# Order of loads in a loop over attention heads, and a rearranged first head

## The diff under test

SyncE issues the load of the next query weights ahead of that of the value weights, in the loop and in the first head, and loads the mask earlier. In the first head, the roundings and subtractions of `cT` go by halves of 512 columns and stand after the small steps of the query projection, ScalarE's order is rearranged, and the filler matmuls (`keep_warm`) are placed anew. The identity matrix has its own semaphore. In the rounding of the normalised rows (`copy_nT`, five places), ScalarE makes the high part in place of VectorE, and the multiplication by the weights goes by halves.

```diff
@@ SyncE
             load(qk_sb[:, QW:QKW], qk[0, :, QW:QKW], L["qk"])
+            load(mask8[:].rearrange("p b s -> p (b s)"), mask.to_broadcast([P, B * S2]), L["mask"])
             load(cT[:, 0], ctxT[:, 0], L["cT0"])
-            load(mask8[:].rearrange("p b s -> p (b s)"), mask.to_broadcast([P, B * S2]), L["mask"])
             load(cT[:, 1], ctxT[:, 1], L["cT1"])
             load(cx[:, 0], ctx[:, 0], L["cx0"])
+
+            sp.wait_ge(qp_ready, 1)
+            load(qk_sb[:], qk[1], L["qk"])
             load(cx[:, 1], ctx[:, 1], L["cx1"])
             load(vo_sb[:], vo[0], L["vo"])
-
-            sp.wait_ge(qp_ready, 1)
-            load(qk_sb[:], qk[1], L["qk"])
...
             with sp.Fori(1, XKV - 1) as j:
+                sp.wait_ge(qp_ready, j + 1)
+                load(qk_sb[:], qk[bass.ds(j + 1, 1)].rearrange("a p n -> p (a n)"), L["qk"])
                 sp.wait_ge(LO["vo"], j)
                 load(vo_sb[:], vo[bass.ds(j, 1)].rearrange("a p n -> p (a n)"), L["vo"])
-                sp.wait_ge(qp_ready, j + 1)
-                load(qk_sb[:], qk[bass.ds(j + 1, 1)].rearrange("a p n -> p (a n)"), L["qk"])
@@ GpSimd
-            nc.gpsimd.memset(ident[:], 0.0).then_inc(s_pool, 1)
+            nc.gpsimd.memset(ident[:], 0.0).then_inc(s_ident, 1)
+            pool.wait_ge(s_ident, 1)
+            nc.gpsimd.affine_select(out=ident[:], in_=ident[:], compare_op=ALU.not_equal, fill=1.0, base=0,
+                                    pattern=[[-1, P]], channel_multiplier=1).then_inc(s_ident, 1)
...
-            select(ident[:], ALU.not_equal, 1.0, 0, [[-1, P]], 1).then_inc(s_const, 1)
@@ TensorE
             def x_score(j, b):
                 for n in range(2):
+                    if isinstance(j, int) and j == 0:
+                        pe.wait_ge(LO["cT"], b * 2 + n + 1)
...
-                if not prev:
-                    pe.wait_ge(LO["cT"], 1)
                 x_score(j, 0)
                 if prev:
                     pe.wait_ge(coT_copied, j * 2 - 1)
                     x_coT(j - 1, 1)
-                else:
-                    pe.wait_ge(LO["cT"], 3)
                 x_score(j, 1)
                 if prev:
                     x_value(j - 1)
+                else:
+                    keep_warm(2, PS[:, 7, :])
+                    x_probT(j, 0)
                 if nxt:
                     pe.wait_ge(s_max, j * 2 + 1)
                     x_q(j + 1)
-                if not prev:
-                    keep_warm(3, PS[:, 7, :])
-                x_probT(j, 0)
                 if prev:
+                    x_probT(j, 0)
                     x_out(j - 1)
...
-            pe.wait_ge(s_const, 4)
-            keep_warm(3, PS[:, 5, :])
+            pe.wait_ge(s_ident, 2)
+            keep_warm(10, PS[:, 5, :])
             to_features(PS[:, 6, :], nrm, norm_ready, 1)
-
-            mm(ACC, ident[:], xt[:], start=True, stop=False, skip_group_check=True)
+            keep_warm(4, PS[:, 5, :])
             x_q(0)
             keep_warm(3, PS[:, 5, :])
             x_qT(0)
-            keep_warm(4, PS[:, 5, :])
+            mm(ACC, ident[:], xt[:], start=True, stop=False, skip_group_check=True)
             x_qproj(0)
-            keep_warm(6, PS[:, 5, :])
+            keep_warm(5, PS[:, 5, :])
             x_head(0, False, True)
@@ ScalarE
+            def nT_high(n, half, width, src):
+                if n == 1:
+                    act.wait_ge(nT_made, 1)
+                else:
+                    act.wait_ge(nT_full, 2 * n - 3 + half)
+                k = slice(half * 2, half * 2 + width)
+                nc.scalar.copy(nTh[:, k], src[:, k]).then_inc(H["nT"], 1)
...
-            act.wait_ge(L["cT0"], 16)
-            nc.scalar.copy(cTh[:, 0], cT[:, 0]).then_inc(H["cT"], 1)
+            nT_high(1, 0, 4, PS[:, 6, :].rearrange("p (k t) -> p k t", k=KD))
+
+            def cT_high(b, n):
+                if n == 0:
+                    act.wait_ge(L[f"cT{b}"], 16)
+                part = slice(n * 512, (n + 1) * 512)
+                nc.scalar.copy(cTh[:, b, :, part], cT[:, b, :, part]).then_inc(H["cT"], 1)
+
             x_copies(0, 0)
             x_copies(0, 1)
-            act.wait_ge(L["cT1"], 16)
-            nc.scalar.copy(cTh[:, 1, 0], cT[:, 1, 0]).then_inc(H["cT"], 1)
+            cT_high(0, 0)
             x_copies(0, 2)
-            nc.scalar.copy(cTh[:, 1, 1], cT[:, 1, 1]).then_inc(H["cT"], 1)
+            cT_high(0, 1)
+            cT_high(1, 0)
+            cT_high(1, 1)
             act.wait_ge(L["cx0"], 16)
             nc.scalar.copy(cxh[:, 0], cx[:, 0]).then_inc(H["cx"], 1)
             qk_high(1)
+            x_exp(0, 0)
             act.wait_ge(L["cx1"], 16)
             nc.scalar.copy(cxh[:, 1, 0:4], cx[:, 1, 0:4]).then_inc(H["cx"], 1)
-            x_exp(0, 0)
+            x_pT_high(0, 0)
+            x_copies(1, 0)
+            x_exp(0, 1)
             nc.scalar.copy(cxh[:, 1, 4:8], cx[:, 1, 4:8]).then_inc(H["cx"], 1)
-            x_copies(1, 0)
-            x_pT_high(0, 0)
-            x_exp(0, 1)
             x_copies(1, 1)
...
+            nT_high(2, 0, 2, nT)
+            nT_high(2, 1, 2, nT)
             in_high(7)
@@ VectorE
+                halves = [slice(0, 2), slice(2, 4)]
                 if v is not None:
-                    V.tensor_tensor(nT[:], src, vec[:, v:v + KD].rearrange("p (k o) -> p k o", o=1).to_broadcast([P, KD, T]),
-                                    ALU.mult).then_inc(nT_full, 1)
-                    dve.wait_ge(nT_full, n - 1)
+                    for half, k in enumerate(halves):
+                        w = vec[:, v + half * 2:v + half * 2 + 2].rearrange("p (k o) -> p k o", o=1)
+                        V.tensor_tensor(nT[:, k], src[:, k], w.to_broadcast([P, 2, T]), ALU.mult).then_inc(nT_full, 1)
+                    dve.wait_ge(nT_full, 2 * n - 2)
                     src = nT
-                for half in range(2):
-                    k = slice(half * 2, half * 2 + 2)
-                    V.tensor_copy(nTh[:, k], src[:, k]).then_inc(nT_ready, 1)
-                    dve.wait_ge(nT_ready, 4 * n - 3 + 2 * half)
-                    V.tensor_tensor(nTl[:, k], src[:, k], nTh[:, k].bitcast(F32), ALU.subtract).then_inc(nT_ready, 1)
+                for half, k in enumerate(halves):
+                    dve.wait_ge(H["nT"], 1 if n == 1 else 2 * n - 2 + half)
+                    V.tensor_tensor(nTl[:, k], src[:, k], nTh[:, k].bitcast(F32), ALU.subtract).then_inc(nT_ready, 2)
...
-            cT_low(0)
-            x_qT(0)
-
             dve.wait_ge(L["mask"], 16)
             settled(V.tensor_scalar(madd, mask8, -MASKED, MASKED, ALU.mult, ALU.add))
+            x_qT(0)
+            cT_low(0, 0)
             x_qp_(0)
-            cT_low(1)
-            cT_low(2)
+            cT_low(0, 1)
+            cT_low(1, 0)
+            cT_low(1, 1)
             x_head(0, False, True)
```

More of the change, by code:

```diff
@@ L251, in build @@
         lo_ready = sem("lo_ready")
-        H = {n: sem("hi_" + n) for n in ("q0", "qk", "vo", "cT", "cx", "qT", "qp", "pT", "coT", "oT", "hT", "aT", "kT", "in",
+        H = {n: sem("hi_" + n) for n in ("q0", "nT", "qk", "vo", "cT", "cx", "qT", "qp", "pT", "coT", "oT", "hT", "aT", "kT", "in",
                                          "v", "aq", "ap")}
@@ L256, in build @@
         s_const = sem("s_const")
+        s_ident = sem("s_ident")
         s_pool = sem("s_pool")
@@ L389, in _ @@
             nc.gpsimd.memset(epsc[:, 2:3], MIX_EPS * LN_EPS).then_inc(s_pool, 1)
-            pool.wait_ge(s_pool, 8)
+            pool.wait_ge(s_pool, 7)
             def select(m, cmp, fill, base, pattern, mul):
@@ L402, in _ @@
             select(amask[:], ALU.is_ge, MASKED, 0, [[-1, P]], 1).then_inc(s_pool, 1)
-            pool.wait_ge(s_pool, 10)
+            pool.wait_ge(s_pool, 9)
             select(tri[:, S:T], ALU.is_ge, 0.0, -S, [[0, S]], 1).then_inc(s_const, 1)
@@ L605, in _ @@
             keep_warm(4, PS[:, 1, :])
-            pe.wait_ge(nT_full, 1)
+            pe.wait_ge(nT_full, 2)
             pe.wait_ge(L["vec"], 16)
@@ L706, in _ @@
             keep_warm(2, PS[:, 1, :])
-            pe.wait_ge(nT_full, 2)
+            pe.wait_ge(nT_full, 4)
             for k in range(KD):
@@ L876, in _ @@
             mm(ACC, ident[:], mid[:], start=False, stop=False, skip_group_check=True)
-            pe.wait_ge(nT_full, 4)
+            pe.wait_ge(nT_full, 8)
             for k in range(KD):
@@ L1006, in _ @@
             nc.scalar.preload_act_table_set("natural_log_exp_and_others")
-            act.wait_ge(s_pool, 8)
+            act.wait_ge(s_pool, 7)
             root(1, rs[:, 0:1], moments[:, 1:2], bias=epsc[:, 1:2])
@@ L1091, in m_exp @@
                        ACT.Exp).then_inc(M["decay"], 1)
-            act.wait_ge(s_const, 4)
+            act.wait_ge(s_const, 3)
             for g, (rows_, c0, c1, bank) in enumerate(CONV):
@@ L1119, in _ @@
             root(4, rs[:, 2:3], ms[:, 0:1], bias=epsc[:, 0:1])
+            nT_high(3, 0, 2, nT)
+            nT_high(3, 1, 2, nT)
```

(12 more changed lines are left out.)

## The computation

```python
q = (text_hidden @ Wq)      # 16 heads of 128
k = (vision_tokens @ Wk)    # 8 heads of 128, each repeated twice
v = (vision_tokens @ Wv)
scores = jnp.where(mask, einsum('bhtd,bhsd->bhts', q, k) / scale, -inf)
attn = softmax(scores, axis=-1)
out = einsum('bhts,bhsd->bhtd', attn, v)
return out.transpose(0, 2, 1, 3).reshape(B, T_text, -1) @ Wo
...
x = x + _L0_xattn_ref(_layernorm(x), ctx_1024, mask, ...)   # 2 x 64 tokens, 2 x 1024 context tokens
x = x + _L0_attn_ref(_layernorm(x), ...)                    # Mamba mixer and 8-expert layer
x = x + _L0_ffn_ref(_layernorm(x), ...)                     # attention and 32-expert layer
```

## Where the time went without the edit

| what | value |
|---|---|
| median of 3 runs | 695.85 us (693.2 to 696.18) |
| the profiled execution's own time | 695.71 us |
| its span | 694.0 us |
| TensorE matmul busy | 645.1 us (93%) |
| VectorE busy | 531.2 us (77%) |
| ScalarE busy | 430.1 us (62%) |
| load of qk_sb, share of the chain that ended last | 5% |
| mean granted TensorE clock | 0.975 |

### Profiler output for the unedited kernel

How to read it: one execution, slowest core, us unless ns; L and a number is a source line. 1 busy time by engine, 2 the same in 40 slices (tenths; PEclk the granted TensorE clock), 3 DMA queues, 4 the chain that set the end, 5 groups by cost and what they waited for, 6 DMA issues and landing times.

```text
span 694.0 us, 9727 instructions
## 1 busy us (share of the span) xinstructions
PE 645.1 (93%) x3368; PEld 533.5 (77%) x3368; DVE 531.2 (77%) x751; ACT 430.1 (62%) x552; POOL 30.2 (4%) x38
## 2 busy tenths in 40 slices
PE   6879778877999999999999999899999999999997
PEld 5768767866988768888888888787776678888886
DVE  5543544535458989999999998798766699999996
ACT  5533433433474829888888887736535578888884
POOL 2600000000053000000000000000000000000000
PEclk9999889999899999999999999999999999999999
DMA  8822022012117618999999999763663499999990
GB/s 321 341 77 76 0 76 76 3 73 76 38 62 304 242 62 331 354 354 357 361 358 350 352 354 357 281 243 122 241 213 100 175 322 339 378 363 361 367 362 33
DMA packets 26085, 160.52 MB, mean 231 GB/s; under 512 B 3024, under 2 KB 3280, under 8 KB 10064
## 3 DMA queue, kind: packets, MB, share of 16 engines
q1 hardware_dynamic: 26064, 160.24, 62.1%
HBM read 159.97 MB, written 0.26 MB: 231 GB/s over the span
## 4 chain that ended last, share of the span: by engine, by line
PE 71%; DVE 11%; DMA 6%; ACT 6%; issue 5%; SPq 1%; ACTq 0%; DVEq 0%
PE PS L429 20%; PE PS L431 19%; PE PS L430 19%; DMA qk_sb<-in_qk 5%; PE PS L845 4%; DVE ring_low L1288 3%; PE PS L500 2%; PE PS L748 2%; PE PS L450 2%; DVE vol L1288 1%; ACT qkh L968 1%; ACT voh L974 1%; ACT high L944 1%; PE PS L696 1%; DMA cT<-in_ctxT 1%
## 5 line engine op out<-in xcount | busy, mean ns | idle before, releaser
L1288 DVE TENSOR_TENSOR ring_low<-ring,high 128x2048 fp32r<-128x2048 f32 (+1 forms) x142 | 286.6, 2020 | 3.8 <-ACT high L944 3.7
L944 ACT CAST high<-ring 128x2048 fp32r<-128x2048 f32 (+1 forms) x140 | 238.3, 1708 | 6.2 <-PE PS L431 6.2
L429 PE MATMUL PS<-high,nTl 128*128 128x512 f32 x316 | 131.1, 415 | 1.5 <-DVE ring_low L1288 1.1
L431 PE MATMUL PS<-ring_low,nTh 128*128 128x512 f32 x316 | 124.0, 392 | 0.0
L430 PE MATMUL PS<-high,nTh 128*128 128x512 f32 x316 | 123.6, 391 | 0.0
L429 PE MATMUL PS<-high,hTl 128*128 128x512 f32 x188 | 73.4, 390 | 1.9 <-DVE hTl L1288 1.9
L431 PE MATMUL PS<-ring_low,hTh 128*128 128x512 f32 x188 | 73.4, 390 | 0.0
L430 PE MATMUL PS<-high,hTh 128*128 128x512 f32 x188 | 73.1, 389 | 0.0
L429 PEld LDWEIGHTS PS<-high,nTl 128*128 128x128 f32 x316 | 59.4, 188 | 13.7 <-DVE ring_low L1288 1.8
L431 PEld LDWEIGHTS PS<-ring_low,nTh 128*128 128x128 f32 x316 | 59.3, 188 | 13.2
L430 PEld LDWEIGHTS PS<-high,nTh 128*128 128x128 f32 x316 | 59.6, 189 | 11.2 <-issue 0.7
(11 more groups left out here) (281 smaller groups left out, 1086.7 us busy)
## 6 DMA issues: line engine op xcount, KB each, us to landing
ring<-in_w SPq DMA_DIRECT2D x64, 1024.0 KB, 4.8
ring<-in_gu SPq DMA_DIRECT2D x33, 1024.0 KB, 7.2
ring<-in_dn SPq DMA_DIRECT2D x33, 512.0 KB, 7.1
ring<-in_wq SPq DMA_DIRECT2D x8, 1024.0 KB, 4.8
ring<-in_wo SPq DMA_DIRECT2D x8, 1024.0 KB, 4.9
vo_sb<-in_vo SPq DMA_DIRECT2D x8, 640.0 KB, 3.9
qk_sb<-in_qk SPq DMA_DIRECT2D x7, 640.0 KB, 4.9
ring<-in_in_w SPq DMA_DIRECT2D x4, 1024.0 KB, 12.4
```

The source lines that it names most:

```text
L429: mm(dst, sl, mh, start=start, stop=False, **kw)
L431: return mm(dst, sh, ml, start=False, stop=stop, **kw)
L944: nc.scalar.copy(high[:, c % HIGHS, 0:n], ring[:, c % SLOTS, 0:n]).then_inc(hi_ready, 1)
L1288: return V.tensor_tensor(dst, src, hi.bitcast(F32), ALU.subtract)
```

## A guess before measuring

The prediction took the head loop to be bound by a ring of work through the next head's query-weight load. Loop 31 us, first head 3 and norms 1 sum to 35: 695.85 - 35 = 661 us, range 652 to 670.

## Timing with the edit

Run time went down by 6.1%.

The changed kernel took 652.6 us (median of 4 runs, 651.14 to 653.68) where the kernel before took 695.1 us in the same comparison. The ratio is 0.939, with a 95% interval of 0.9361 to 0.9419, so about 42 us were gained; the profiled executions differ by 694.0 - 649.4 = 44.6 us of span.

A forecast was written before the change was run, and what follows sets the result against it.

The forecast's parts named there:

- The main cause: Head loop: the next head's query load, issued behind the wait for low value weights, delays coTl, for which TensorE waits.
- the loop's term: Head loop: issuing the query load first gains 5.1 us for each of six loads, 31 us in all.
- The wait: Head loop: query load issued 4.0 us earlier, landing in the same 4.75 us, brings coTl about 4.1 us earlier per head.
- the shorter queue in the first head: First head: the next query load no longer queues behind two others; counted within that head's 3 us.
- The clock: Loop's value and query stages: eighteen matmuls at 0.12 instead of 0.22 us may give another 1.0 to 1.7 us, partly hidden.
- The first head: First head: query projection and next query load start about 2 us earlier, with less queueing; 3 us gained.
- the four norms: Four norms: each loses one VectorE rounding pass each way to ScalarE; 1 us gained together.
- The way to the other side: GpSimd stalls first head over 10 us; softmax-bound loop gains under 1 us per head; near 700 us; slower given 0.02.

## Afterwards

### Why the prediction was right in the way and short in the size

The forecast was 661 us with a range of 652 to 670; measured were 652.6 us. That is only 0.6 us inside the range, and one of the four runs (651.14) lay below it, so it is partly luck that the range held. The gain was forecast at 35 us and came to 42.5.

The main cause was right. SyncE issued the next head's query load behind a wait for the low part of the value weights, in program order, although the buffer had been free for some 4 us; through ScalarE's and VectorE's orders this held TensorE up in each of six heads. Exchanging these two loads in the loop alone gained 39.2 us (37.1 to 41.2) of the 42.5, and with only them put back in the changed kernel 3.3 us (2.0 to 4.7) of the gain were left.

The step that was mis-sized is the loop's term: 5.1 us for each of six loads, 31 us in all. Measured were 24.65 - 18.0 = 6.6 us per head, and 39.2 us in all with the loads exchanged alone. A run with 18 filler matmuls in each wait of TensorE, and the loads as late as before, splits it into two parts: there the granted clock in the loop was 1.00 in place of 0.86 to 0.93, and a head took 22.92 us.

- The wait was put at 4.1 us per head, with the load at an unchanged 4.75 us. It was worth 22.92 - 18.0 = 4.9 us. The load goes out 3.9 us earlier (0.45 us after the start of the matmul that frees its buffer, in place of 4.35 us) and it also lands faster, in 3.8 us (median) in place of 4.9, now that it goes ahead of the value load and that load follows 3.3 us behind it. The forecast counted the shorter queue in the first head but not in the loop. With the query load moved ahead of the value load but still issued late, the kernel gained 13 us (10.7 to 15.8), a part of it by the clock. With 18 us per head TensorE is busy throughout; of the waits only one, of 2.3 us, is left in the loop's first head.
- The clock was put at about 1.0 us per head, "part of it hidden" behind the row maximum and the exponential. With the fillers a head took 24.65 - 22.92 = 1.73 us less than before, with the query load still landing in 4.9 us: all of it was on the path. One head in the trace of before shows where (coTl is the low part of the transposed context sum `co`, for which TensorE waits; start us, us, engine line op out<-in, idle time and its releaser):

```profile
123.40 0.55 PE L429 MATMUL PS<-coTh,vol 128*128 128x256 f32 x1 [4.57 <-DVE coTl L1288]
...
123.75 0.42 PE L430 MATMUL PS<-coTh,voh 128*128 128x256 f32 x1
...
123.97 0.42 PE L431 MATMUL PS<-coTl,voh 128*128 128x256 f32 x1
...
126.74 0.35 PE L429 MATMUL PS<-qkh,nTl 128*128 128x256 f32 x1
```

The first 15 matmuls after the wait (256 columns, value and query stages) take 126.74 - 123.40 = 3.34 us at a granted clock of 0.51, the lower of TensorE's two levels (1.2 GHz in place of 2.4), where the pace of 0.12 us after the change makes 15 x 0.12 = 1.8 us. That is 1.5 us lost, in a window whose mean clock was 0.93; in a window at 0.86 all 18 matmuls of the two stages ran at the slow pace.

The first head was put at 3 us and the four norms at 1 us, 4 us together; everything but the loop's order measured 3.3 us (2.0 to 4.7). Of that the stretch after the cross-attention, from the last transposes of `co` to the end, took 488.0 us against 489.1, which is the norms' 1 us: it took 487.9 and 488.0 us in the two traces with the new norms and 489.0 to 489.1 in the five with the old ones, but the norms were not run alone. Nor was the first head; the split between it and the norms rests on the traces.

The way to the other side, a GpSimd fed later and a loop held by the softmax chain, did not come about: GpSimd's first context subtraction starts at 18.3 us against 18.2, its last at 28.3 against 28.2, and the loop, once the load was early, was held by TensorE.

### What to carry to other kernels

Where one engine issues several loads in program order, each behind its own semaphore, order them by when their buffers come free: a wait for the later buffer holds back the load of the earlier one, and here this was worth 39 us of 694 for two exchanged pairs of lines. When a once-a-round wait on TensorE's path is priced, add the matmuls that follow it at the lower clock; a filler that fits into the wait measures that share by itself (1.7 of 6.6 us per head here). Size fillers from the trace's own records: 36 of them took 8.0 us, outlasted the wait and made this kernel 1.2% slower, where 18 gained 1.8%.

### What was not expected of the hardware

- A 128x128 f32 matmul on the identity stands as two records and takes 0.223 us (8.04 us for 36) at a granted clock of 1.00, twice what had been taken for one.
- With nearly the same wait in each head, how far the clock fell varied: with the old wait kept and the query load ahead of the value load, TensorE's six waits were 3.02 to 3.41 us, yet five heads took 21.27 to 24.05 us at granted clocks of 1.00 to 0.86, and that kernel's times spread from 678.37 to 687.17 us, against 651.14 to 653.68 us for the kernel whose loop has no wait.
- Two 640 KB loads issued within 0.6 us of each other by SyncE delayed the second alone: with the value load first it took 3.9 us from issue to landing and the query load 4.9; with the query load first that took 3.9 and the value load 4.9 (medians). Issued 3.3 us apart, they took 3.8 and 3.9 us. The Trainium skill's page "DMA: Bandwidth & Descriptors", section "Issuing engines are not separate DMA queues", says that DMAs started by different engines run on the same 16 DMA engines and interleave. No run here starts the two loads from different engines; from one engine, the rows look like a queue, as the first load was not slowed.
